# Two-of-eight expert layer: expert outputs added to the tokens' rows tile by tile, instead of gathered and combined at the end

### What is the reference?

```python
def _routed_moe(x, gate_w, w0, w1, wo):
    logits = jnp.einsum('td,de->te', x, gate_w)
    top_logits, top_idx = jax.lax.top_k(logits, K)          # K = 2
    top_w = jax.nn.softmax(top_logits, axis=-1)
    cw = jnp.zeros((T, E)).at[jnp.arange(T)[:, None], top_idx].add(top_w)
    out = jnp.zeros_like(x)
    for e in range(E):
        h = jax.nn.silu(x @ w0[e]) * (x @ w1[e])
        out = out + cw[:, e:e + 1] * (h @ wo[e])
    return out
...
x = x + _L1_ffn_ref(_layernorm(x, axis=-1), L1_ffn_gate_w, L1_ffn_w0, L1_ffn_w1, L1_ffn_wo, ...)
```

### What was edited?

The second DRAM table and the combining at the end are gone. Each sorted row grows by four values: the token's number, its two gates and its first expert; DVE writes them beside the normalised rows before the scatter, and empty slots carry a token number outside the output. SP writes all of X to the output right after the first expert weights, and reads the four values of all 39 x 128 slots back as one table. For each slot tile, POOL then gathers the tokens' output rows from DRAM into XR, multiplies YS by the slot's gate, adds, and scatters the sums back to the output; slots with a number outside are skipped. Each gather waits for the scatter of the tile before. YS is freed by POOL's addition instead of by a store. The last tile's product is multiplied and added by DVE straight out of PSUM. XR and the tables lie over constants that are no longer used.

```diff
+C_TOK = C_T40 + SLOT_TILES
+C_ALL = C_TOK + NT
+ROW = D + 4
+NO_TOKEN = 1.0e6
...
+    c[:, C_TOK:C_TOK + NT] = p * NT + np.arange(NT)[None, :]
...
-    rows_dram = nc.dram_tensor("sorted_rows", (SLOT_TILES * P, D), F32).ap()
-    y_dram = nc.dram_tensor("expert_rows", (SLOT_TILES * P, D), F32).ap()
+    rows_dram = nc.dram_tensor("sorted_rows", (SLOT_TILES * P, ROW), F32).ap()
...
-        XN = area(scr, 0, NT, D)
-        rT = area(scr, 8192, KT_D, T)
+        XN = area(scr, 0, NT, ROW)
+        rT = area(scr, 8256, KT_D, T)
...
+        XR = cst[:, C_REL:C_REL + D]
+        at_tables = C_REL + D
+        payload = cst[:, at_tables:at_tables + 4 * SLOT_TILES].rearrange("p (i c) -> p i c", c=4)
+        tile_expert, gate_of, other_gate = [cst[:, at_tables + (4 + k) * SLOT_TILES:at_tables + (5 + k) * SLOT_TILES]
+                                            for k in range(3)]
+        token = cst[:, at_tables + 7 * SLOT_TILES:at_tables + 8 * SLOT_TILES].bitcast(I32)
...
+            dve.wait_ge(r["gate_exp"], 1)
+            ch.done(dve.tensor_scalar(gates[:, 0, :], gate_tmp[:, 1, :], 1.0, None, ALU.add))
+            ch.done(dve.reciprocal(gates[:, 0, :], gates[:, 0, :]))
+            ch.done(dve.tensor_tensor(gates[:, 1, :], gates[:, 0, :], gate_tmp[:, 1, :], ALU.mult))
+            dve.wait_ge(r["kept"], NT)
+            for k, src in enumerate((cst[:, C_TOK:C_TOK + NT], gates[:, 0, :], gates[:, 1, :], best_f[:, :, 0])):
+                dve.tensor_copy(XN[:, :, D + k], src)
...
             dve.tensor_copy(slots, slot_f).then_inc(r["plan_ready"], 1)
-            dve.tensor_tensor(pair_slots[:, 0, :], slot_f[:, 0, :], slot_f[:, 1, :], ALU.min)
-            dve.tensor_tensor(pair_slots[:, 1, :], slot_f[:, 0, :], slot_f[:, 1, :], ALU.max)
-            dve.tensor_tensor(in_order[:, 0, :], slot_f[:, 0, :], slot_f[:, 1, :], ALU.is_lt)
-            dve.tensor_tensor(in_order[:, 1, :], slot_f[:, 0, :], slot_f[:, 1, :], ALU.is_ge)
...
+            dve.tensor_copy(tile_expert, of_tile)
...
-            dve.wait_ge(r["gate_exp"], 1)
-            ch.done(dve.tensor_scalar(gates[:, 0, :], gate_tmp[:, 1, :], 1.0, None, ALU.add))
-            ch.done(dve.reciprocal(gates[:, 0, :], gates[:, 0, :]))
-            ch.done(dve.tensor_tensor(gates[:, 1, :], gates[:, 0, :], gate_tmp[:, 1, :], ALU.mult))
-            for k in range(2):
-                dve.tensor_tensor(gate_parts[:, k, 0, :], in_order[:, k, :], gates[:, 0, :], ALU.mult)
-                last = dve.tensor_tensor(gate_parts[:, k, 1, :], in_order[:, 1 - k, :], gates[:, 1, :], ALU.mult)
-            ch.done(last)
-            for k in range(2):
-                last = dve.tensor_tensor(pair_gates[:, k, :], gate_parts[:, k, 0, :], gate_parts[:, k, 1, :], ALU.add)
-            last.then_inc(r["gate_ready"], 1)
...
-                act.dma_start(XS[:, par, :], rows_dram[bass.ds(i * P, P), :]).then_inc(rows_in[par], 16)
+                act.dma_start(XS[:, par, :], rows_dram[bass.ds(i * P, P), 0:D]).then_inc(rows_in[par], 16)
...
-                    act.wait_ge(y_out, i * 16)
+                    act.wait_ge(ex["y_taken"], i)
                 act.copy(YS, ps[:, YBANK, :]).then_inc(ex["y_ready"], 1)
-
-            def store_y(i):
-                act.wait_ge(ex["y_ready"], i + 2)
-                act.dma_start(y_dram[bass.ds(i * P, P), :], YS).then_inc(y_out, 16)
...
-                    if c == (UPS + 1 if last else 7) and not (known and i <= 1):
-                        store_y(i - 2)
...
-            take_y(SLOT_TILES - 1)
-            store_y(SLOT_TILES - 1)
...
+            i = SLOT_TILES - 1
+            dve.wait_ge(row_in, 16 * (i + 1))
+            dve.wait_ge(ex["chunk_used"], y_full(i))
+            dve.scalar_tensor_tensor(out=XR, in0=ps[:, YBANK, :], scalar=gate_of[:, i:i + 1], in1=XR, op0=ALU.mult,
+                                     op1=ALU.add).then_inc(ex["last_row"], 1)
...
-        def gather_low(pool):
-            pool.wait_ge(y_out, 16 * (SLOT_TILES - 1))
-            for n in range(NT):
-                pool.indirect_dma_start(
-                    out=LOW_Y[:, n, :], out_offset=None, in_=y_dram[0:(SLOT_TILES - 1) * P, :],
-                    in_offset=bass.IndirectOffsetOnAxis(ap=pair_slots[:, 0, n:n + 1], axis=0)
-                ).then_inc(gathered_low[n // 4], 16)
-
-        def gather_high(pool):
-            pool.wait_ge(y_out, 16 * SLOT_TILES)
-            for n in range(NT):
-                pool.indirect_dma_start(
-                    out=HIGH_Y[:, n, :], out_offset=None, in_=y_dram,
-                    in_offset=bass.IndirectOffsetOnAxis(ap=pair_slots[:, 1, n:n + 1], axis=0)
-                ).then_inc(gathered_high[n // 4], 16)
-
-        def dve_combine(dve, ch):
+        def pool_experts(pool, ch):
+
             ch.fresh()
-            dve.wait_ge(r["gate_ready"], 1)
-            for n in range(NT):
-                if n % 4 == 0:
-                    dve.wait_ge(gathered_low[n // 4], 64)
-                ch.done(dve.scalar_tensor_tensor(out=X[:, n, :], in0=LOW_Y[:, n, :], scalar=pair_gates[:, 0, n:n + 1],
-                                                 in1=X[:, n, :], op0=ALU.mult, op1=ALU.add))
-            for n in range(NT):
-                if n % 4 == 0:
-                    dve.wait_ge(gathered_high[n // 4], 64)
-                dve.scalar_tensor_tensor(out=X[:, n, :], in0=HIGH_Y[:, n, :], scalar=pair_gates[:, 1, n:n + 1],
-                                         in1=X[:, n, :], op0=ALU.mult, op1=ALU.add).then_inc(combined, 1)
+            pool.wait_ge(r["plan_ready"], 2)
+            pool.wait_ge(payload_in, 16)
+            pool.tensor_copy(token, payload[:, :, 0])
+            ch.done(pool.tensor_tensor(other_gate, payload[:, :, 3], tile_expert, ALU.subtract))
+            ch.done(pool.tensor_tensor(other_gate, other_gate, other_gate, ALU.mult))
+            ch.done(pool.tensor_scalar(other_gate, other_gate, 1.0, None, ALU.min))
+            ch.done(pool.tensor_tensor(gate_of, payload[:, :, 2], payload[:, :, 1], ALU.subtract))
+            ch.done(pool.tensor_tensor(gate_of, gate_of, other_gate, ALU.mult))
+            ch.done(pool.tensor_tensor(gate_of, gate_of, payload[:, :, 1], ALU.add))
+            pool.wait_ge(stored_x, 16)
+            for i in range(SLOT_TILES):
+                at_token = bass.IndirectOffsetOnAxis(ap=token[:, i:i + 1], axis=0)
+                if i > 0:
+                    pool.wait_ge(row_out, 16 * i)
+                pool.indirect_dma_start(out=XR, out_offset=None, in_=out_rows, in_offset=at_token,
+                                        bounds_check=P * NT - 1, oob_is_err=False).then_inc(row_in, 16)
+                if i < SLOT_TILES - 1:
+                    pool.wait_ge(ex["y_ready"], i + 2)
+                    ch.done(pool.tensor_scalar(YS, YS, gate_of[:, i:i + 1], None, ALU.mult))
+                    pool.wait_ge(row_in, 16 * (i + 1))
+                    ch.done(pool.tensor_tensor(XR, XR, YS, ALU.add))
+                    pool.sem_inc(ex["y_taken"], 1)
+                else:
+                    pool.wait_ge(ex["last_row"], 1)
+                pool.indirect_dma_start(out=out_rows, out_offset=at_token, in_=XR, in_offset=None,
+                                        bounds_check=P * NT - 1, oob_is_err=False).then_inc(row_out, 16)
...
+            sp.dma_start(out, X[:, :, :]).then_inc(stored_x, 16)
+            sp.wait_ge(r["scattered"], 16 * 2 * NT)
+            sp.dma_start(payload, rows_dram.rearrange("(i p) d -> p i d", p=P)[:, :, D:ROW]).then_inc(payload_in, 16)
             sp.wait_ge(r["plan_ready"], 2)
             for e in range(2, NE):
 
                 n = sp.value_load(plan[0:1, 3, e - 1:e], min_val=CHUNKS + BEFORE_Y, max_val=SLOT_TILES * CHUNKS + BEFORE_Y)
                 sp.wait_ge(ex["chunk_used"], n)
                 load_expert(sp, e)
-            for n in range(NT):
-                sp.wait_ge(combined, n + 1)
-                sp.dma_start(out[:, n, :], X[:, n, :]).then_inc(s_out, 16)
-            sp.wait_ge(s_out, 16 * NT)
+            sp.wait_ge(row_out, 16 * SLOT_TILES)
...
-            pool.memset(zeros, 0.0).then_inc(zeros_ready, 1)
-            pool.wait_ge(zeros_ready, 1)
+            ch.fresh()
+            ch.done(pool.memset(zeros, 0.0))
+            ch.done(pool.memset(zeros[:, D:D + 1], NO_TOKEN))
             pool.dma_start(rows_dram.rearrange("(i p) d -> p i d", p=P),
-                           zeros.rearrange("p (o d) -> p o d", o=1).to_broadcast([P, SLOT_TILES, D])
+                           zeros.rearrange("p (o d) -> p o d", o=1).to_broadcast([P, SLOT_TILES, ROW])
...
-            pool.wait_ge(r["scattered"], 16 * 2 * NT)
-            gather_low(pool)
-            gather_high(pool)
+            pool_experts(pool, ch)
```

More of the change, by code:

```diff
@@ L52 @@
 C_T40 = C_K16 + 16
-C_ALL = C_T40 + SLOT_TILES
+C_TOK = C_T40 + SLOT_TILES
+C_ALL = C_TOK + NT
+ROW = D + 4
+NO_TOKEN = 1.0e6
 def constants():
@@ L2067, in decoder @@
```

(27 more changed lines are left out.)

### Where does the old version spend its time?

The page is one execution under the profiler, slowest core; times in us unless marked ns, Lnnn a source line. Parts: engine busy times, 40 slices in busy tenths (PEclk is TensorE's granted clock), DMA queues, the critical chain, the costliest instruction groups (busy, mean ns, idle before and its releaser), DMA issues.

```text
span 2546.1 us, 35031 instructions
## 1 busy us (share of the span) xinstructions
PE 2160.5 (85%) x11128; PEld 1690.7 (66%) x11128; DVE 1833.0 (72%) x3020; ACT 1213.1 (48%) x2231; POOL 355.0 (14%) x746
## 2 busy tenths in 40 slices
PE   4998898882659999999489999962799999999991
PEld 3666666651327788877358787852588888888881
DVE  4688888888764666656347766442699999999994
ACT  2455444440534344442222333220688888888880
POOL 1022211112441110000212111025000000000005
PEclk9999999985789999999889999655899999999996
DMA  5000000000600000000243333042114133123006
GB/s 212 1 1 9 8 8 8 8 9 9 260 0 13 15 16 12 14 16 13 40 92 88 83 78 91 1 198 111 46 60 195 33 128 128 59 102 128 29 21 206
DMA packets 84548, 162.18 MB, mean 64 GB/s; under 512 B 33712, under 2 KB 58544, under 8 KB 80368
## 3 DMA queue, kind: packets, MB, share of 16 engines
q1 hardware_dynamic: 65600, 113.66, 14.0%
q0 software_dynamic: 7632, 27.00, 3.0%
q10 hardware_dynamic: 11232, 20.45, 2.4%
HBM read 96.59 MB, written 33.03 MB: 51 GB/s over the span
## 4 chain that ended last, share of the span: by engine, by line
PE 64%; DVE 19%; POOL 6%; issue 6%; ACT 3%; DMA 1%; SPq 1%; DVEq 0%; PEld 0%; ACTq 0%; POOLq 0%; PEldq 0%
PE ps L670 18%; PE ps L2384 8%; PE ps L2386 8%; PE ps L2385 8%; PE ps L1127 4%; PE ps L1446 3%; PE ps L1149 2%; DVE scr L887 2%; DVE small L520 2%; DVE small L1682 1%; PE ps L2379 1%; PE ps L1458 1%; POOL sorted_rows L2241 1%; PE ps L747 1%; PE ps L1138 1%
## 5 line engine op out<-in xcount | busy, mean ns | idle before, releaser
L2506 DVE TENSOR_TENSOR ring<-W,ring 128x1024 fp32r<-128x1024 f32 x390 | 456.3, 1220 | 37.7 <-ACT ring_last L2462 21.6
L2462 ACT CAST ring<-W 128x1024 fp32r x390 | 398.2, 1053 | 121.2 <-PE ps L2386 112.6
L670 PE MATMUL ps<-scr,W 128*128 128x256 f32 (+1 forms) x1408 | 338.1, 385 | 12.4 <-DVEq L1744 4.3
L670 PEld LDWEIGHTS ps<-scr,W 128*128 128x128 f32 (+1 forms) x1408 | 252.7, 189 | 60.8 <-issue 10.2
L670 PE MATMUL ps<-W,scr 128*128 128x512 f32 x512 | 253.6, 641 | 17.8 <-DVE scr L951 9.3
L2384 PE MATMUL ps<-ring,rows_turned 128*128 128x512 f32 x546 | 216.8, 397 | 6.4 <-DVE ring L2506 6.4
L2386 PE MATMUL ps<-ring,rows_turned 128*128 128x512 f32 x546 | 213.6, 391 | 0.0
L2385 PE MATMUL ps<-ring,rows_turned 128*128 128x512 f32 x546 | 213.5, 391 | 0.0
L834 ACT ACTIVATE scr<-scr,small 128x128 f32<-128x128 f32 (+1 forms) x256 | 113.3, 443 | 186.6 <-DVE small L893 186.6
L670 PEld LDWEIGHTS ps<-W,scr 128*128 128x128 f32 x512 | 99.9, 205 | 131.7 <-issue 104.3
L1223 ACT COPY scr<-ps 128x512 f32<-128x512 f32 x64 | 37.5, 586 | 219.6 <-PE ps L1138 219.6
(11 more groups left out here) (286 smaller groups left out, 4518.1 us busy)
## 6 DMA issues: line engine op xcount, KB each, us to landing
W<-in_w SPq DMA_DIRECT2D x16, 2048.0 KB, 12.4
W<-in_wo SPq DMA_DIRECT2D x8, 2048.0 KB, 17.2
sorted_rows<-scr POOLq DMA_DIRECT2D x1, 9984.0 KB, 43.2
rowb<-sorted_rows ACTq DMA_DIRECT2D x39, 256.0 KB, 2.7
expert_rows<-scr ACTq DMA_DIRECT2D x39, 256.0 KB, 2.0
query_rows<-q_high SPq DMA_DIRECT2D x64, 128.0 KB, 3.0
key_rows<-k_high SPq DMA_DIRECT2D x64, 128.0 KB, 3.2
W<-in_w_qkv SPq DMA_DIRECT2D x2, 3072.0 KB, 12.5
```

The costliest lines, as they stand in the source:

```text
L670: last = pe.matmul(o, w(k), x(k), start=(k == 0), stop=(k == KT_D - 1))
L2462: act.copy(ring[slot][:, 0, :], chunk_of_weights(off[c >= UPS], c)).then_inc(ex["chunk_high"], 1)
L2506: dve.tensor_tensor(ring[slot][:, 1, :], chunk_of_weights(off[c >= UPS], c), ring[slot][:, 0, :].bitcast(F32), ALU.subtract).then_inc(ex[" ...
```

### What were the times without the change?

| | before |
|---|---|
| median of 3 runs | 2541.82 us (2539.43 to 2546.17) |
| the profiled execution | 2547.9 us, span 2546.1 us |
| busy share | PE 85%, DVE 72%, ACT 48%, POOL 14% |
| chain that ended last, by engine | PE 64%, DVE 19%, POOL 6%, issue 6%, ACT 3%, DMA 1% |
| L2506 DVE, the low part of a chunk, 128x1024, x390 | 456.3 us, 1220 ns each |
| L2462 ACT, the high part of a chunk, x390 | 398.2 us, 1053 ns each |
| L2527 and L2535 POOL, the gathers, x16 each | 17.0 and 16.4 us, 1064 and 1026 ns each |

### What did the forecast say?

PE was taken as busy throughout the tiles, with DVE having only 1.1 us of a tile's 17.7 to give. Tail -40, four values +2 and tiles +15 gave -23 us, 2519 us, with 2504 to about 2557 as the range.

### Faster or slower?

Run time went down by 1.2%.

The kernel after takes 2510.58 us (median of 4 runs, 2509.47 to 2513.97) against 2543.99 us for the kernel before (median of 4): 33.4 us less, a ratio of 0.9876 with a 95% interval of 0.986 to 0.9892. The profiled execution took 2513.97 us, its span is 2512.1 us, 34.0 less than the span of before.

What follows compares the result with a forecast made beforehand.

Steps and rivals of the forecast that it cites:

- the tiles lost nothing: In the 39 tiles: POOL's operations fall into DVE's waits or beside its PSUM reads, nothing is lost, time 2504 us.
- POOL held DVE up for the whole of its operations: In the tiles: both POOL operations hold DVE for 1.25 us each, 53 us lost against 38 gained, about 2557 us.
- The tail: Behind the second-to-last product's copy: one chain of about 16 to 17 us, end near 2506, 40 us gained.
- The front: Before the tiles: writing the row's four values before the scatter and reading them back costs about 2 us.
- The tiles: In the 39 tiles: POOL's multiply and add delay DVE 0.7 to 2.5 us per tile; likeliest loss 0.4 x 38 = 15 us.

### Why was the prediction right, and where its terms were off?

The change was forecast to take 23 us off, to 2519 us (2504 if the tiles lost nothing, about 2557 if POOL held DVE up for the whole of its operations); it took 33.4 us off, to 2510.58. The main cause is the tail. Before, 32 gathers, the additions and the stores of X followed the last tiles one behind the other; now 38 of 39 tiles put their rows into the output while PE works on the tiles behind them. From the last transposes of the hidden rows to the end there were 59.6 us and are 25.5, which is 34.1 of the 34.0 us between the two spans (the rest cancels). Taking the whole tail away from the kernel before, with its stores per tile left in, brought it from 2543.45 to 2501.53 us; so 42 us were there to be had, nearly all of them in the tail (59.6 us before, 16.4 with it taken away), and the change got 33. That the sum came as near as 10 us is in part luck: the gain of the tail was forecast 6 us too high and the loss in the tiles 13 us too high, and the two errors offset each other.

Point by point:

**The tail, forecast at 40 us of gain.** The forecast followed one chain on POOL behind the second-to-last product (multiply, add, scatter, gather, DVE's addition, last scatter) and had it end near 2506. SP's wait for the last scatter ended a little earlier, at 2504.0. But the path was another: the last gather had landed at 2498.7, 2.1 us after its issue, and DVE's addition then waited for PE's last product, which the forecast did not have, until 2500.2. The rows (start, us, engine, line, operation, idle time before it and what ended that):

```profile
2496.57 1.04 POOL L2532 DMA_INDIRECT cst<-out_x,cst  x1 [1.93 <-DMA out_x<-cst]
2500.29 0.75 DVE L2505 SCALAR_TENSOR_TENSOR cst<-ps,cst 128x512 f32<-128x512 f32 x1 [5.44 <-PE ps L2380]
```

With these inputs the last transfers moved no rows (0.00 MB of DMA from 2480 on), and they landed in 2.1 to 2.6 us where 2.9 (scatter) and 3.6 (gather) were the medians. What the sum left out is the end of POOL's queue: its drain takes 10.3 us and ends some 9 us after POOL's last indirect DMA, at 2511.9. With the last tile's two transfers left out, POOL's drain ended at 2504.9 and the tail was 8.3 us shorter. Before, the same drain had run behind the additions and stores of X (the issue of POOL's last gather ended at 2534.8, its drain at 2543.5, the program at 2546.1) and cost nothing. So this term was 34 and not 40.

**The front, forecast at 2 us of loss.** Writing token, gates and expert into the rows cost nothing: from the last group of PE's matmuls in the routing to the first scatter there are 14.8 us before and 14.9 after, since DVE does it while it would wait for PE's counts. The first tile's rows, loaded beside the read-back of the four values, took 3.96 us instead of 2.82. In all 1.0 us.

**The tiles, forecast at 15 us of loss.** This is the step that failed. The mechanism was right: a POOL operation that reads SBUF and a DVE operation with two inputs in SBUF hold each other up. But I took the price from a place where POOL had come first and DVE waited for its end. Here DVE is mostly there first: its low parts (a chunk of weights less its rounded high part, twelve in a tile) follow each other without a gap, and POOL's operation often waits until DVE turns to an operation that reads PSUM. One tile of the kernel after, timelines of DVE and POOL (L2492 is the low part, two inputs in SBUF; L2484 and L2479 have one in PSUM):

```profile
2206.28 4.62 DVE L2492 TENSOR_TENSOR ring<-W,ring 128x1024 fp32r<-128x1024 f32 x4
2210.83 1.21 DVE L2484 TENSOR_TENSOR hidden_turned<-ps,hidden_turned 128x1024 fp32r<-128x1024 f32 x1
2211.96 1.20 DVE L2492 TENSOR_TENSOR ring<-W,ring 128x1024 fp32r<-128x1024 f32 x1
2213.10 1.21 DVE L2492 TENSOR_TENSOR ring_last<-W,ring_last 128x1024 fp32r<-128x1024 f32 x1
2214.23 2.34 DVE L2492 TENSOR_TENSOR ring<-W,ring 128x1024 fp32r<-128x1024 f32 x2
2216.50 1.20 DVE L2479 TENSOR_TENSOR scr<-scr,ps 128x1024 f32<-128x1024 f32 x1
```

```profile
2208.42 3.93 POOL L2536 TENSOR_SCALAR scr<-scr,cst 128x512 f32<-128x512 f32 x1 [7.16 <-ACT scr L2435]
2212.43 5.32 POOL L2538 TENSOR_TENSOR cst<-cst,scr 128x512 f32<-128x512 f32 x1
```

The multiplication starts under four low parts and ends at 2212.35, 0.3 us after L2484; the addition starts at 2212.43 under the next four and ends at 2217.75, as L2479 ends. No low part was held up in this tile. It is not so in all of them. In another tile, the four low parts that took 4.62 us above take 6.20, since POOL came in between them twice:

```profile
1869.66 6.20 DVE L2492 TENSOR_TENSOR ring<-W,ring 128x1024 fp32r<-128x1024 f32 x4
```

```profile
1870.72 2.66 POOL L2536 TENSOR_SCALAR scr<-scr,cst 128x512 f32<-128x512 f32 x1 [8.10 <-ACT scr L2435]
1873.46 1.32 POOL L2538 TENSOR_TENSOR cst<-cst,scr 128x512 f32<-128x512 f32 x1
```

In the whole trace 20 of the 38 multiplications held one low part up, by 0.2 to 0.4 us, and 6 of the 38 additions one, by 0.6 to 1.15 us: 26 of 468 low parts. Over all tiles DVE lost 13.4 us, 0.35 us per tile, where I had allowed 0.7 to 2.5. That is less than the 1.1 us which DVE has to spare in a tile of 17.7, so it cost next to nothing: without POOL's two operations the kernel took 2512.35 us, as long as with them. With each made twice DVE lost 2.5 us per tile, had no idle time left, and the kernel took 2564.62 us in its one run. That DVE can lose 1.1 us per tile before the kernel gets longer, as the prediction had it, holds then; the share of a POOL operation that DVE pays for was mis-sized. The Trainium skill, "SBUF — State Buffer", section "Who interferes with whom", states that a VectorE instruction with two SBUF inputs contends with a GpSimd instruction that reads SBUF, and that issue order decides who blocks. That they contend agrees with the 3.93 and 5.32 us of POOL here and with the 2.80 us of DVE in the kernel before, where POOL was first. The order does not agree throughout: the addition that started at 2212.43 was passed over by three low parts that started after it, at 2213.10 and from 2214.23 on, and each of them took its usual 1.2 us.

The sum as measured is then -34.1 + 1.0 + 1.9 us in the three stretches, and -2.8 us of difference between runs in the stages ahead. The tiles' 1.9 us is small but more than scatter: by one trace each, the two kernels with the old work in the tiles took 688.3 and 688.2 us for them (the kernel before, and the same with its tail taken away), the two with the new work 690.2 and 690.3 (the kernel after, and the same without the last tile's transfers), and 689.5 without POOL's two operations.

What stays open: why POOL's drain takes its 9 us behind the last indirect DMA wasn't tried, only that the program's end follows it. Where the other 1.2 us of the tiles come from wasn't tried either. Nor was it tried whether the tiles would slow down with other routings, which fill the last tiles.

### What carries over to other kernels?

Work that reads only a finished piece can go from the tail to an engine that is idle in the main loop, and its price there isn't its length but what it takes from the engine that sets the pace: find that engine's idle time per turn (here 1.1 us of 17.7) and compare. Where two engines hold each other up, ask which one comes first in the new place: here the one with back-to-back instructions mostly kept the other waiting, and the price taken from a place with the other order was far too high (0.35 us per tile against 0.7 to 2.5). In a new tail, follow every engine that still has work, here PE's last product beside POOL's chain, and count to the last event of every queue, not only to the last data that lands.

### What did the runs show of the hardware that was not expected?

POOL waits over several DVE instructions, not just one: an addition of 1.3 us took up to 5.33 us while DVE ran low parts without a break. Where an operation of POOL did come in between low parts, an addition cost the low part up to 1.15 us and a multiplication of the same size 0.4.

POOL's issue of an indirect DMA is stretched too: 1.06 and 1.03 us on average for the two groups of gathers behind the tiles of the kernel before, 1.64 us for the gathers in the tiles of the kernel after (up to 7.35), and 2.21 us with POOL's two operations left out. In the kernel after the 15 gathers whose issue met no low part took 1.04 to 1.06 us, and the other 24 took 1.13 to 7.35.

The end of POOL's queue lies about 9 us after the issue of its last indirect DMA: 2534.8 to 2543.5 in the kernel before, 2502.8 to 2511.9 after, 2495.95 to 2504.9 without the last tile's transfers. Without the gathers at the end, where the last indirect DMA is a routing scatter that ended at 1785.8, the drain ended at 1790.5, 4.7 us later, so the length is not a constant.
